# Reciprocals of the recurrent denominators as a power of minus one on GpSimd

## What was changed

The two halves of the reciprocal leave VectorE. GpSimd raises den to the power of a tile of minus ones, 128x512 in one instruction, between the two sums and the update of the state. VectorE waits for it between the two operations of `finish_wkv`.

```diff
+        mone = sb("mone", [P, ND])
...
-        d_rden = event("d_rden", 2)
+        g_rden = event("g_rden")
...
+            dve.memset(mone[:, :], -1.0)
...
-            def invert(s, j):
-                if j == 0:
-                    dve.wait_ge(g_den.sem, g_den.at(s))
-                dve.reciprocal(den[:, j, :], den[:, j, :]).then_inc(d_rden.sem, 1)
-
             def finish_wkv(s):
                 dve.wait_ge(a_thr.sem, a_thr.at(s))
+                dve.wait_ge(g_den.sem, g_den.at(s))
                 stt(flat(num), flat(thr), 1.0, flat(num), ALU.add, ALU.mult).then_inc(d_num.sem, 1)
-                invert(s, 1)
-                dve.wait_ge(d_rden.sem, d_rden.at(s))
+                dve.wait_ge(g_rden.sem, g_rden.at(s))
                 dve.wait_ge(d_num.sem, d_num.at(s))
                 tt(num, num, den, ALU.mult).then_inc(d_wkv.sem, 1)
...
-                if A and g == 0:
-                    invert(a, 0)
...
                 pool.wait_ge(g_den.sem, g_den.at(s))
+                by = mone[:, :].rearrange("p (j a) -> p j a", a=1).to_broadcast([P, ND, TOK])
+                pool.tensor_tensor(den, den, by, ALU.pow).then_inc(g_rden.sem, 1)
                 by = decay[:, :].rearrange("p (j a) -> p j a", a=1).to_broadcast([P, ND, TOK])
                 pool.tensor_tensor(Sd, Sd, by, ALU.mult).then_inc(g_state.sem, 1)
```

## What the kernel has to compute

```python
denominator_out = (denominator - exp_k) / exp_w + exp_k * exp_u
numerator_out = (numerator - exp_k_v) / exp_w + exp_k_v * exp_u
return jax.nn.sigmoid(r) * numerator_out / denominator_out @ W_out.T
```

## Baseline

| what | value |
|---|---|
| median of three runs | 1238.54 us (1237.36 to 1246.43) |
| the profiled execution | 1249.41 us, span 1247.6 us |
| TensorE busy | 1093.2 us, 88% of the span |
| VectorE busy | 842.8 us, 68% |
| ScalarE busy | 651.7 us, 52% |
| GpSimd busy | 573.4 us, 46% |
| reciprocals of den, L1232 on VectorE | 32 of 128x256, 1737 to 1747 ns each |

### Profiler output for the unedited kernel

One profiled execution on the slowest core, in us unless ns is written; L12 is line 12 of the kernel. 1 busy time (PEld: TensorE's weight loads), 2 busy tenths in 40 slices (PEclk: granted clock), 3 DMA queues, 4 the chain that ended last, 5 costly groups with the idle time before them and its releaser, 6 DMA issues.

```text
span 1247.6 us, 21336 instructions
## 1 busy us (share of the span) xinstructions
PE 1093.2 (88%) x6580; PEld 834.6 (67%) x6580; DVE 842.8 (68%) x1706; ACT 651.7 (52%) x1924; POOL 573.4 (46%) x567
## 2 busy tenths in 40 slices
PE   4788999999999999998879999999989877888853
PEld 2556767767667677666657777777767765776642
DVE  2265698797898898898957566565554423655548
ACT  0166666656666666665556666667663333333110
POOL 5444347547457456465353532511112035554565
PEclk9578999999999999998989999999999897988877
DMA  9503224242243221012122133122223455666434
GB/s 257 166 1 134 65 95 135 70 142 101 90 159 105 89 105 50 35 62 73 49 83 69 62 116 100 61 94 77 94 85 104 142 161 157 194 201 192 131 101 140
DMA packets 110525, 135.47 MB, mean 109 GB/s; under 512 B 10176, under 2 KB 98128, under 8 KB 110416
## 3 DMA queue, kind: packets, MB, share of 16 engines
q1 hardware_dynamic: 98896, 102.63, 25.7%
q0 software_dynamic: 11520, 31.47, 7.9%
HBM read 60.66 MB, written 73.40 MB: 107 GB/s over the span
## 4 chain that ended last, share of the span: by engine, by line
PE 62%; DVE 20%; issue 7%; another core or an unknown queue 5%; ACT 4%; POOL 1%; SPq 1%; DMA 1%; DVEq 0%; ACTq 0%; POOLq 0%
PE bS L735 8%; PE bT L562 8%; PE bY L792 7%; PE bM L548 6%; DVE Sc L1255 4%; PE bO L756 3%; DVE nmx L1257 3%; PE bS L833 3%; PE bU L665 3%; PE bC L835 2%; PE bM L596 2%; PE bT L792 2%; PE bU L692 2%; PE bM L555 2%
## 5 line engine op out<-in xcount | busy, mean ns | idle before, releaser
L1011 ACT ACTIVATE Sc<-Sc,nmx 128x256 f32<-128x256 f32 x512 | 252.8, 500 | 0.0
L1255 DVE TENSOR_SCALAR Sc<-bS 128x1024 f32<-128x1024 f32 x128 | 155.2, 1213 | 143.1 <-PE bS L735 137.4
L1019 ACT ACTIVATE PT<-bT 128x512 f32<-128x512 f32 x256 | 151.5, 592 | 174.3 <-PE bT L562 163.2
L1680 POOL DMA_INDIRECT yg<-Ys,yslots x120 | 117.0, 975 | 140.3 <-DMA Ys<-PT 62.1
L562 PE MATMUL bT<-idn,Sc 128*128 128x128 f32 x1024 | 169.2, 289 | 10.4 <-ACT PT L1019 9.7
L562 PEld LDWEIGHTS bT<-idn,Sc 128*128 128x128 f32 x1024 | 116.0, 144 | 86.1 <-issue 54.8
L1656 POOL DMA_INDIRECT Xs<-x,slots x120 | 119.0, 992 | 109.8 <-DVE slots L1349 81.5
L1606 POOL TENSOR_TENSOR rstd<-vpe,mhalf 128x2 f32<-128x2 f32 x48 | 35.4, 738 | 277.3 <-DVE vpe L1180 276.8
L1257 DVE TENSOR_REDUCE nmx<-Sc 128x4 f32<-128x1024 f32 x128 | 156.2, 1220 | 4.4
L735 PE MATMUL bS<-KT,QT 32*128 32x256 f32 x1024 | 152.0, 416 | 3.0 <-DVE Sc L1255 3.0
L735 PEld LDWEIGHTS bS<-KT,QT 32*128 32x128 f32 x1024 | 91.1, 191 | 41.8 <-issue 32.0
(11 more groups left out here) (211 smaller groups left out, 2070.4 us busy)
## 6 DMA issues: line engine op xcount, KB each, us to landing
Xs<-Wo SPq DMA_DIRECT2D x16, 1664.0 KB, 8.2
xb<-Xs SPq DMA_DIRECT2D x152, 128.0 KB
Ys<-PT SPq DMA_DIRECT2D x43, 256.0 KB
Ys<-yb SPq DMA_DIRECT2D x33, 256.0 KB
W<-w SPq DMA_DIRECT2D x4, 1152.0 KB, 11.7
xTs<-xT SPq DMA_DIRECT2D x16, 256.0 KB
x<-x SPq DMA_DIRECT2D x16, 256.0 KB, 3.9
Base<-stg SPq DMA_DIRECT2D x15, 256.0 KB
```

What stands on the lines that cost most here:

```text
L1011: last = fn(Sc[:, n % 3, m, t, :], Sc[:, n % 3, m, t, :], ACT.Exp, bias=nmx[:, n % 3, m, t:t + 1], accum_out=rs[:, s % 2, t, h:h + 1])
L1019: fn(flat(PT[:, h % RING]), bT[:, :], ACT.Copy).then_inc(a_pt.sem, 1)
L1255: ts(Sc[:, n % 3].rearrange("p m t k -> p (m t k)"), flat(bS[:, :, :]), CLAMP, -CLAMP, ALU.min, ALU.max).then_inc(d_clip.sem, 1)
L1680: pool.indirect_dma_start(yg[:, j % AHEAD, k, :], None, Ys[e.k], bass.IndirectOffsetOnAxis(ap=yslots[:, l, q:q + 1], axis=0)).then_inc(s_y ...
```

## Measured

Slower: a run takes 86.2% more time than it did.

The kernel after takes 2316.07 us (median of 10 runs, 2309.55 to 2328.01) against 1246.46 us of the kernel before (10 runs beside it): a ratio of 1.8619, 95% interval 1.8556 to 1.8681. The loss is 1,070 us, 66.9 us for each of the 16 powers. The profiled execution took 2321.04 us, its span is 2319.2 us. Executions of one kernel fall into a faster and a slower state: the ratios in this document compare the faster ones, while the medians are of all runs.

A forecast was written before the change was run, and what follows sets the result against it. TensorE and VectorE were taken to set the pace (45.37 and 43.03 of 47.7 us). Power 73.7 us less 6.8 free is 66.9 per step, times 16 about 1,070 us added: 2,310 us, range 1,380 to 3,500.

The forecast's parts named there:

- Faster or slower: Whole kernel: slower by over 1% had chance 0.86, within 1% 0.05, faster by over 1% 0.09.
- The length of the power: GpSimd's 128x512 power: 73.7 us with half the small power's 0.57 us paid once; 146.6 us were all per element.
- The slack: Free per step: 2.4 us before L1337, about 0.9 us it already waits, 3.5 us of reciprocals taken out; 6.8 us.
- Why VectorE would stand: At L1337, VectorE's small operation on two SBUF tiles would stand until GpSimd's power ends, holding clips and maxima; net 66.9 us per step.
- TensorE's clock: TensorE after a long stop: the prediction's sum had no term for it running slower.
- The gain from the reciprocals taken off VectorE: VectorE's queue: 3.5 us per step removed, TensorE idle only 2.3 us in about ten tight steps; at most some 20 us.
- The rival: GpSimd's power: 0.57 us all start-up, about 1.9 us long, hides; kernel near 1,222 us. Faster by over 1% had 0.09.

## Review

### Why the time came out as predicted, and which steps did not hold

**The main cause.** A float32 power on GpSimd takes 82 us for 128x512, 16 times, on an engine that had 28.15 us of work in a period of 47.7. GpSimd's own work is then 109.7 us in a period of 116.9, and 1890.4 us over the run, more than the whole kernel before. Each step passes through the power: VectorE, and behind it TensorE, soon stop for something that GpSimd makes in or after it, and the next power starts only some 36 us after the last has ended. With a product of the same shape in the power's place the kernel took 1230.56 us; with the power on half of the columns (41.2 us) 1672.14 us; with the whole power 2316.07 us. From half to whole, 40.8 us more of power made the step 40.2 us longer.

**Faster or slower.** Slower was forecast, at 2,310 us against 2316.07 measured. That closeness is luck: two terms of the sum were each about 8 us per step too small, the power's length by 8.3 and the free time by 8.3 over the whole run, and one is subtracted from the other. Of the mechanism, the length of the power on the step's path held; the reason given for VectorE's stop did not.

**The length of the power: mis-sized, too small.** It was put at 73.7 us, by reading the excess of the 128x2 power (0.57 us over a sum) as half start-up, half cost per element, 0.143 us a column. It measured 81.96 us, 0.159 us a column. The direction of that reading was right, and so was its bound of 146.6 us; the split was an assumption.

**The slack: mis-sized, too small.** 6.8 us per step of the power were to be free, with VectorE stopping 2.4 us after the power's start. VectorE in fact went on for 12.6 us. In the steady steps 12 to 13 us of the whole power did not show, and 8 to 13 us of the half power. Over the whole run it was 82.0 - 66.9 = 15.1 us per power, since the longer last steps hide more: 14 to 24 us in the last four periods between powers.

**Why VectorE would stand: wrong.** The step that failed said that a small VectorE operation on two SBUF tiles, on the router's counts, would wait to the power's end as such operations wait for GpSimd's sums. Before, that operation took 1.07 us in most steps, ending with a sum. In the kernel after it fell into 11 of the 16 powers (the sum counted on all 16), and took 0.17 us in each of them. What stopped VectorE in its place was the product that needs the reciprocals, 69 us per step.

**But that wait is not the cause either.** With VectorE making its own reciprocals and the power's result needed by nobody, the kernel still took 2277.2 us. VectorE then stood 1,040 us for the inverse roots of the norms, which GpSimd makes after the power. The queue's occupation sets the time; which consumer is seen waiting depends on what asks first.

**A term put at nothing: TensorE's clock.** The sum had no price for TensorE running slower after a long stop. In the stretch after the power its granted clock was 0.56, and its busy time in a period rose from 45.37 to 50.78 us. TensorE's operations are on the chain there, so by this estimate up to 5.4 us of the 69 us that a steady step grew by can be this, a consequence of the power. No run tests it apart.

**The gain from the reciprocals taken off VectorE.** It was put at 20 us at most. With a product in place of the power the ratio to the kernel before was 0.9948 (0.9894 to 1.0002): some 6 us of 1243.36, at most 13, with whatever the new place of the operation costs already taken off.

**The rival, a power of about 1.9 us that hides** and a time near 1,222 us: that is about what the product, 1.04 us long, gave (1230.56 us). It rested on the whole excess of the small power being start-up, and the 64-column power (10.5 us) shows that it is not.

### What to carry to other kernels

Before moving an operation to an idle engine, find the same operation of that engine in the trace, however small, and compare it with a plain one: a power on two columns that costs as much as a sum on 256 is a warning that is worth a bound per element. Then set its length against the engine's free time per period, not per run: GpSimd was idle for 54% of the span, but in a steady step for 19.5 us of 47.7, and 12 to 13 us of the whole power could hide there. When the engine's queue is full, moving the consumer's wait elsewhere brought little back here (39 us of 1,070); what counted was the length.

### What the runs showed of the hardware

**The power's cost is linear in the columns.** 128x2 took 0.738 us, 128x64 10.548, 128x256 41.156, 128x512 81.957: 0.158 to 0.159 us for each column in every interval, and about 0.4 us to start. It was the same for exponents of minus one and plus one and did not vary from step to step (81.936 to 81.966 us). VectorE's reciprocal of 128x256 took 1.744 us, a 24th of the power's time. The Trainium skill's page "GPSIMD Engine Reference", section "3. Performance versus the Vector engine", puts GpSimd's elementwise sum at about twice VectorE's time (4497 ns against 2293 on 2048 columns). The trace agrees roughly for plain operations: on 128x512 a product took 1.04 us and a sum 1.28 us on GpSimd, against 0.69 us for a product on VectorE, 1.5 and 1.9 times. The power is far off that ratio.

**A long GpSimd instruction need not shut VectorE out.** Beside GpSimd's sums and products VectorE's operations on two SBUF tiles took longer and ended with them: 1.07 us beside a sum and 0.73 us beside a product for an operation of 0.17 us. The power, which reads two SBUF operands too, held none that the timelines show: the 0.17 us operation ran inside 11 of the 16 powers at that length, and in the step shown a 0.68 us one on 128x512 did too. The Trainium skill's page "SBUF — State Buffer", section "SBUF: two separate sides", says that the pair of ports shared by the two engines is "an exclusive lock, not a bandwidth split", taken for the whole instruction by whichever starts first. The sums and products agree with that. The power does not, and the measurement decides: by that rule the operation on the router's counts would have stood for 80 us.

**TensorE's clock comes back late.** In the 69.3 us in which it was busy for 7.4, the granted clock was 0.57, and it stayed at 0.56, near its lower level of 1.2 GHz, through the next 12.8 us although TensorE was busy in 11.1 of them; then it was 1.00. Eight matmuls that took 1.89 us in the kernel before took 3.75 us right after the power. TensorE's busy time rose from 1093.2 to 1138.8 us with as many matmuls, 6,580.
